# An expert layer on TensorE: hidden units on the partitions, and the first weights loaded tile by tile

**Trace summary.** The page is one execution under the profiler, slowest core; times in us unless marked ns, Lnnn a source line. Parts: engine busy times, 40 slices in busy tenths (PEclk is TensorE's granted clock), DMA queues, the critical chain, the costliest instruction groups (busy, mean ns, idle before and its releaser), DMA issues. The chain is left out here.

```text
span 1371.1 us, 20357 instructions
## 1 busy us (share of the span) xinstructions
PE 1279.4 (93%) x6154; PEld 735.9 (54%) x6155; DVE 727.4 (53%) x1621; ACT 429.6 (31%) x474; POOL 214.6 (16%) x426
## 2 busy tenths in 40 slices
PE   6999999987999999999999999989749999999996
PEld 3677676663444444444444434348626666666664
DVE  3265545445666666666666666608634444444442
ACT  1321221211355555555555555532121111111110
POOL 0011030202000000000000000000542333333332
PEclk8899999896999999999999999999659999999998
DMA  6112353131542442442442422046331111111110
GB/s 189 54 24 93 154 138 123 62 142 74 182 124 65 121 123 62 123 123 62 123 123 62 123 62 62 9 145 215 103 96 39 47 49 46 46 46 46 46 46 27
DMA packets 88692, 123.26 MB, mean 90 GB/s; under 512 B 44432, under 2 KB 64864, under 8 KB 88144
## 3 DMA queue, kind: packets, MB, share of 16 engines
q1 hardware_dynamic: 75952, 79.91, 20.3%
q0 software_dynamic: 11888, 39.74, 8.7%
q10 hardware_dynamic: 816, 3.15, 0.7%
HBM read 75.26 MB, written 44.06 MB: 87 GB/s over the span
## 5 line engine op out<-in xcount | busy, mean ns | idle before, releaser
L215 DVE TENSOR_REDUCE s_nmax<-h_ps_m 128x1 f32<-128x512 f32 x488 | 314.3, 686 | 178.3 <-PE h_ps_m L209 177.7
L929 ACT ACTIVATE h_expd<-h_ps_e 128x1024 f32<-128x1024 f32 x256 | 262.1, 1024 | 237.1 <-PE h_ps_e L947 232.3
L963 PE MATMUL h_ps_o<-h_expd,h_ones 128*32 128x512 f32 x1024 | 270.7, 604 | 0.0
L963 PE MATMUL h_ps_o<-h_expd,s_vh 128*32 128x512 f32 x1024 | 270.7, 604 | 0.0
L1590 PE MATMUL ps_y<-w,vals_t 128*128 x624 | 145.1, 386 | 0.0
L1571 PE MATMUL ps_h<-w,xs_c 128*128 x312 | 143.2, 602 | 0.7 <-DVE xs_c L1515 0.7
L1633 ACT ACTIVATE vals_t<-ps_h 128x1024 f32<-128x1024 f32 x39 | 40.0, 1024 | 290.2 <-DVE ps_h L1508 290.2
L578 PE MATMUL a_ps_v<-a_val,a_expd 128*128 128x257 f32 x512 | 123.4, 396 | 5.1 <-ACT a_expd L456 4.5
L1590 PEld LDWEIGHTS ps_y<-w,vals_t 128*128 128x128 f32 x624 | 115.3, 190 | 19.1
L578 PEld LDWEIGHTS a_ps_v<-a_val,a_expd 128*128 128x128 f32 x512 | 100.4, 198 | 26.1 <-ACT a_expd L456 6.5
L963 PEld LDWEIGHTS h_ps_o<-h_expd,s_vh 128*32 128x32 f32 x1024 | 38.8, 108 | 93.5 <-issue 93.2
(11 more groups left out here) (204 smaller groups left out, 1623.3 us busy)
## 6 DMA issues: line engine op xcount, KB each, us to landing
w<-in_w POOLq DMA_DIRECT2D x16, 1024.0 KB, 6.6
qk_scr<-a_head_hi SPq DMA_DIRECT2D x16, 512.0 KB, 2.6
qk_scr<-a_head_lo SPq DMA_DIRECT2D x16, 512.0 KB, 3.6
xs<-xs_scr SPq DMA_DIRECT2D x39, 128.5 KB, 2.1
a_x_t<-in_x_t POOLq DMA_DIRECT2D x4, 1024.0 KB, 10.1
r_scr<-a_res POOLq DMA_DIRECT2D x4, 1024.0 KB, 5.5
v_scr<-res SPq DMA_DIRECT2D x4, 1024.0 KB, 3.9
s_vh<-v_scr SPq DMA_DIRECT2D x32, 128.0 KB, 2.6
```

The lines of the kernel that those rows point to most:

```text
L215: self.nc.vector.tensor_reduce(self.nmax[k][:, nb, half:half + 1], ps_m[:, half, :], AX.X, ALU.max, negate=True).then_inc(self.v_max, 1)
L929: nc.scalar.activation(expd[:, m % RING, :], flat(ps_e[m % 2]), ACT.Exp, scale=SCALE).then_inc(a_exp, 1)
L963: mm = nc.tensor.matmul(ps_o[k][c:c + D, :], w, expd[:, m % RING, half * HALF:(half + 1) * HALF], start=(m == 0), stop=(m == NB - 1))
```

**Old kernel.**

| what | value |
|---|---|
| median of 3 runs (lowest to highest) | 1369.21 us (1366.96 to 1370.71) |
| profiled execution, its span | 1372.98 us, 1371.1 us |
| window 960 to 1031 us (output phase, start of the expert phase) | TensorE busy 42.76 us, granted clock 0.62, DMA 97 GB/s |
| window 1031 to 1360 us (tiles) | TensorE busy 326.99 of 329 us, granted clock 1.00, VectorE 134.12, ScalarE 38.93, GpSimd 118.32, DMA share 0.15, 45 GB/s |
| tile 0's first layer, L1571, at the start | 6.42 us, from 1022.26 us on |
| from its end to the first hidden turn | bias half 0.71 us, gelu 1.03 us |
| copy of the turned hidden tile, L1531 | 1225 ns, 39 times |
| one weight load of the first layer, L1571 | 194 ns mean |

**Task.**

```python
def expert_step(acc, inp):
    w1, bb1, w2, bb2, e = inp
    h = jax.nn.gelu(xt @ w1 + bb1, approximate=False)
    y = h @ w2 + bb2
    return (acc + y * (routes == e)[:, None].astype(y.dtype), None)
...
t = t + _L1_ffn_ref(_ln_t(t), ...)
```

**Change tried.** The first layer swaps its operands: blocks of 128 hidden units of the weights are loaded into the array, the turned tokens move through, and the hidden units come out on the partitions, as the second layer wants them. The hidden turns, their copy and the bias matmuls are gone. The first bias is one add for all eight blocks, by a table with units on the partitions; the second bias, spread to all partitions by DMA in the output phase, is added to the gathered residual rows. The first weights are no longer kept in SBUF: each tile's 1 MB comes by DMA into one of two buffers. The hidden tile and its PSUM have two buffers, and the loop takes two tiles per turn.

```diff
-                    pool.dma_start(keep["w1"][:, e], io["w1"][e].rearrange("(t p) m -> p t m", p=P)).then_inc(sems["w_in"], 16)
...
+                sp.dma_start(keep["b1_t"][:, :, :], io["b1_t"]).then_inc(sems["bias_in"], 16)
...
+                        sp.dma_start(keep["res0"][:, :, :], io["b2"].partition_broadcast(P)).then_inc(sems["bias_in"], 16)
...
+        w1_now = [keep["lnt"][:, :, :].rearrange("p t c -> p (t c)")[:, k * CT * H:(k + 1) * CT * H].rearrange("p (t h) -> p t h", h=H)
+                  for k in range(2)]
+        hid_t = [keep["vals_t"][:, k, :, :] for k in range(2)]
...
-                sp.wait_ge(padded, 16 * E)
                 sp.wait_ge(scattered, 16 * (TB - NB))
-                sp.wait_ge(last_scattered, 16 * NB)
-                sp.wait_ge(v_start, 1)
+                sp.wait_ge(v_experts, 1)
...
+                def weights(i, k, first=False):
+                    e = sp.value_load(texp_i[0:1, bass.ds(i, 1)], min_val=0, max_val=E - 1)
+                    if not first:
+                        sp.wait_ge(pe_hid, i - 1)
+                    sp.dma_start(w1_now[k], io["w1"][bass.ds(e, 1)].rearrange("o (t p) m -> p (o t) m", p=P)).then_inc(w1_in[k], 16)
+                def tokens(i):
                     sp.wait_ge(pe_xs, i)
                     sp.wait_ge(g_taken, i)
                     load(i)
+                weights(0, 0, first=True)
+                sp.wait_ge(padded, 16 * E)
+                sp.wait_ge(last_scattered, 16 * NB)
+                sp.wait_ge(v_start, 1)
+                load(0)
+                weights(1, 1, first=True)
+                tokens(1)
+                with sp.Fori(0, (TILES - 3) // 2) as p:
+                    for k in range(2):
+                        tokens(2 * p + 2 + k)
+                        weights(2 * p + 2 + k, k)
...
+                def biased(i, k):
+                    e = expert(i)
+                    dve.wait_ge(pe_hid, i + 1)
+                    blocks = flat(ps_h[k]).rearrange("p (k n) -> p k n", n=P)
+                    nc.vector.tensor_tensor(blocks, blocks,
+                                            b1_t[:, bass.ds(e, 1), :].rearrange("p o (k n) -> p (o k) n", n=1).to_broadcast([P, KC, P]),
+                                            ALU.add).then_inc(v_biased, 1)
...
+                    nc.vector.tensor_tensor(t_rows[:, :], t_rows[:, :], b2_all[:, bass.ds(e, 1), :].rearrange("p o n -> p (o n)"),
+                                            ALU.add).then_inc(v_rows, 1)
                     dve.wait_ge(pe_ys, i + 1)
...
+                def first_layer(i, k, nth, first=False):
+                    pe.wait_ge(w1_in[k], 16 * nth)
+                    if not first:
+                        pe.wait_ge(a_gelu, i - 1)
                     pe.wait_ge(v_xs, i + 1)
-                    for half in range(2):
-                        cols = slice(half * HALF, (half + 1) * HALF)
+                    for c in range(KC):
                         for t in range(CT):
-                            last = nc.tensor.matmul(ps_h[:, half, :], xs_c[:, t, :],
-                                                    w1[:, bass.ds(e, 1), t, cols].rearrange("p o n -> p (o n)"),
-                                                    start=(t == 0), stop=(t == CT - 1))
+                            last = nc.tensor.matmul(ps_h[k][:, c // 4, c % 4 * P:(c % 4 + 1) * P], w1_now[k][:, t, c * P:(c + 1) * P],
+                                                    xs_c[:, t, :], start=(t == 0), stop=(t == CT - 1))
+                    last.then_inc(pe_hid, 1)
-                def turn_hidden(i):
...
-                    nc.tensor.matmul(ps_y[:, 0:C], pick[:, :], bias_st[:, H:H + C], start=True, stop=False)
...
+                def tile(i, parity=0, nth=1, first=False, next_tile=True, ahead=True):
                     if next_tile:
+                        first_layer(i + 1, 1 - parity, nth, first)
                     if ahead:
                         tokens(i + 2)
+                    second_layer(i, parity, first)
...
+                    nc.scalar.activation(hid_t[k].rearrange("p k n -> p (k n)"), flat(ps_h[k]), ACT.Gelu).then_inc(a_gelu, 1)
```

More of the change, by code:

```diff
@@ L1041, in res_load @@
     sp.dma_start(keep[f"res{b % 2}"][:, :, :], io["r_scr"][b].rearrange("(j p) c -> p j c", p=P)).then_inc(sems[f"res_in{b % 2}"], 16)
-def bias_rows(keep):
-    return keep["res0"][:, :, :].rearrange("p j c -> p (j c)")[0:2 * E, 0:H + C]
-TABLE_CONSTS = (("expert_no", [P, E]), ("region", [P, E]), ("expert_of", [P, 1]), ("steps128", [P, TB]), ("tile_no", [P, TILES]))
+TABLE_CONSTS = (("expert_no", [P, E]), ("region", [P, E]), ("steps128", [P, TB]), ("tile_no", [P, TILES]))
 def rows_out(pool, io, keep, sems, b):
@@ L1102, in _ @@
                     sp.dma_start(keep[name][:, :], io[name]).then_inc(sems["table_in"], 16)
-                for name in ("bias_mask", "row_expert"):
-                    sp.dma_start(keep[name][:, :], io[name]).then_inc(sems["bias_in"], 16)
+                sp.dma_start(keep["b1_t"][:, :, :], io["b1_t"]).then_inc(sems["bias_in"], 16)
                 for b in range(B):
@@ L1306, in sem @@
             return ctx.enter_context(nc.semaphore(name))
-        w1, w2, prior = keep["w1"], keep["w2"], keep["prior"]
+        w2, prior = keep["w2"], keep["prior"]
         ident = keep["ident"]
[L1310 to L1314, removed]
+        expert_no, region, steps128, tile_no = (keep[n] for n, _ in TABLE_CONSTS)
+        b1_t, b2_all = keep["b1_t"], keep["res0"]
         count, ntile, end = sb("count", [P, E]), sb("ntile", [P, E]), sb("end", [P, E])
@@ L1321, in expert_phase @@
         texp, texp_i = sb("texp", [P, TILES]), sb("texp_i", [P, TILES], I32)
-        pick_all, pick = sb("pick_all", [2 * E, TILES]), sb("pick", [2 * E, P], F32R)
-        bias1 = keep["lnt"][:, :, :].rearrange("p t c -> p (t c)")[:, 0:E * H].rearrange("p (e h) -> p e h", h=H)
-        expert_pick = sb("expert_pick", [2 * E, E, P], F32R)
         xs, xs_c = sb("xs", [P, C + 1]), sb("xs_c", [P, CT, P])
-        flat_vals = keep["vals_t"][:, :, :, :].rearrange("p t j c -> p (t j c)")
-        hid, hid_c = flat_vals[:, 0:H], flat_vals[:, H:2 * H].rearrange("p (k n) -> p k n", n=P)
+        w1_now = [keep["lnt"][:, :, :].rearrange("p t c -> p (t c)")[:, k * CT * H:(k + 1) * CT * H].rearrange("p (t h) -> p t h", h=H)
+                  for k in range(2)]
+        hid_t = [keep["vals_t"][:, k, :, :] for k in range(2)]
         ys = sb("ys", [P, C])
@@ L1335, in expert_phase @@
         t_rows, pause = sb("t_rows", [P, C]), sb("pause", [P, 5])
-        ps_h, ps_t = ps("ps_h", [P, 2, HALF]), ps("ps_ht", [P, 2, HALF])
+        ps_h = [ps(f"ps_h{k}", [P, 2, HALF]) for k in range(2)]
         ps_x, ps_y = ps("ps_x", [P, HALF]), ps("ps_y", [P, HALF])
@@ L1345, in expert_phase, with tiles @@
         v_step, v_pad, v_start = sem("v_step2"), sem("v_pad"), sem("v_start")
[L1346 to L1350, removed]
+        w1_in = [sem(f"w1_in{k}") for k in range(2)]
+        v_experts, v_xs, v_biased, v_rows, v_ys = sem("v_experts"), sem("v_xs"), sem("v_biased"), sem("v_rows"), sem("v_ys")
+        pe_xs, pe_hid, pe_ys = sem("pe_xs"), sem("pe_hid"), sem("pe_ys")
         a_gelu = sem("a_gelu")
         all_consts = 16 * len(TABLE_CONSTS)
-        spread_from = [ps_h, ps_t]
+        def tiles(eng, tile):
+            tile(0, first=True)
+            with eng.Fori(0, (TILES - 3) // 2) as p:
+                tile(2 * p + 1, parity=1)
+                tile(2 * p + 2)
+            tile(TILES - 2, parity=1, ahead=False)
+            tile(TILES - 1, next_tile=False, ahead=False)
         with nc.Block() as block:
@@ L1376, in load @@
                     sp.dma_start(xs[:, :], io["xs_scr"][bass.ds(row, P), :]).then_inc(xs_in, 16)
-                load(0)
-                with sp.Fori(1, TILES) as i:
+                def weights(i, k, first=False):
[4 more added lines that the diff above has]
+                def tokens(i):
                     sp.wait_ge(pe_xs, i)
@@ L1383, in _ @@
                     load(i)
+                weights(0, 0, first=True)
[9 more added lines that the diff above has]
+                        weights(2 * p + 2 + k, k)
+                tokens(TILES - 1)
+                weights(TILES - 1, 0)
             @block.gpsimd
@@ L1460, in _ @@
                 nc.vector.tensor_copy(pad_pos[:, :], prior[:, TB, :]).then_inc(v_pad, 1)
[L1462 to L1465, removed]
                 step(nc.vector.tensor_tensor(count[:, :], prior[:, TB, :], region[:, :], ALU.subtract))
@@ L1484, in _ @@
                 step(nc.vector.tensor_scalar(texp[:, :], texp[:, :], float(E - 1), None, ALU.min))
-                st.did(nc.vector.tensor_scalar(pick_all[:, :], texp[0:2 * E, :], expert_of[0:2 * E, :], None, ALU.is_equal))
-                nc.vector.tensor_copy(texp_i[:, :], texp[:, :]).then_inc(v_pick_all, 1)
-                st.wait()
+                nc.vector.tensor_copy(texp_i[:, :], texp[:, :]).then_inc(v_experts, 1)
```

(107 more changed lines are left out.)

**Outcome.** The edit saved 3.3% of the run time.

The kernel takes 1323.87 us (1320.23 to 1326.94, 4 runs) against 1368.34 us (1366.96 to 1370.71, 4 runs) before: a ratio of 0.967, interval 0.964 to 0.970, 44.5 us less. The profiled execution took 1324.85 us, its span is 1323.0 us.

The account below looks back on a forecast made before the run. TensorE was taken to bound the expert tiles, 8.49 us each; 1.0 us less over 38 tiles gives 38 us, plus some 2 us at the ends, less 0.6 us at the start. Forecast 1333 us, range 1317 to 1355.

Parts of the forecast that it names:

- 38 us off the tiles: Expert phase: the tile goes from 8.49 to 7.5 us, 1.0 us less, over 38 tiles.
- A first layer of 32 small instructions takes 3.6 us: First layer of each tile: 32 instructions of 128 columns at an estimated 0.112 us each, where it was 8 of 512.
- The strongest way to slower: First layer: fp32 weight loads take 0.16 us each, layer 5.1 us, tile 9.0, kernel about 1385 us; slower had chance 0.12.
- The small bias matmul is worth 0.31 us a tile: TensorE, each tile: removing the second bias saves 0.31 us, part of 1.18 us removed with the hidden turns.
- worst case of 4.0 us for the first layer: First layer: up to 4.0 us if each instruction pays what the second layer pays above its columns; tile 7.9 us.
- The weights, 1 MB a tile, stay hidden: DMA per tile: new weights land in about 6.6 us, asked for well over one tile ahead, so should stay hidden.
- The gather through GpSimd has little slack: Row gather, result to new add: comes round in 6.2 to 7.2 us; if weights slow it, tile up to 8 us.
- The start and the end bring some 2 us, less 0.6: Tile 1 and last tile wait less, some 2 us saved; first layer at low clock gives back some 0.6 us.

**Why the prediction was right, and where its sizes were off.**

The main cause: TensorE's own time sets the tile, before and after, and the change took 1.24 us of it away (0.87 + 0.31 + 0.19 less 0.13). Before, 8.49 us were 0.87 hidden turns + 3.44 first layer + 0.22 token turns + 0.31 small bias matmul + 3.65 second layer; after, 7.25 us are 3.57 + 0.22 + 3.46. Putting eight hidden turns per tile back into the new kernel cost 33.1 us (1356.99 against 1323.87), the small matmul 19.6 us (1343.45), both 54.6 us (1378.51), which is more than the whole gain of 44.5 us; each of these differences is good to some 3 us, and in the traces the tile grew by 0.87, 0.50 and 1.37 us. Without the stream of weights the tile stayed at 7.25 us. The granted clock was 1.00 over the tiles in both kernels, so it has no part in this.

- **1333 us, between 1317 and 1355, likely faster.** Measured 1323.87. The mechanism held; the gain of 44.5 us was some 9 us larger than the 35 forecast. Of that, 3 us lie between the forecast and its own terms: 38 us off the tiles and 2 less 0.6 at the ends lead from 1369.2 to 1329.8 us, and nothing is named for the rest.
- **A first layer of 32 small instructions takes 3.6 us.** It takes 3.57. The estimate came from the router's matmuls at half the clock, 0.224 us each; at the full clock each new one comes 0.112 us after the last. In the Trainium skill, "TensorE: Matmul & The Clock Gate", section "LDWEIGHTS (loading the stationary operand)", a load's time goes by its columns P, as P / 1.2 ns; an estimate from this is 107 ns for 128 columns. The trace comes close with its 112 ns at the full clock, but load and matmul overlap there, so it doesn't show the load's time alone. At tile 0, where the clock was largely at its lower level of 1.2 GHz (granted 0.55 from 1021.6 to 1028.3 us), the 32 took 6.67 us, 0.208 each. In the runs with work put back the same 32 took 5.34 us at a granted clock of 0.70 and 6.77 us at 0.54.
- **The strongest way to slower: 0.16 us per weight load, since one is recorded with 0.19 us.** It failed. A load's record in the new first layer is still 195 ns long, but they come every 112 ns. A record's length includes what overlaps; only the distance between starts is a price.
- **The small bias matmul is worth 0.31 us a tile.** This is the term that was mis-sized: it was worth 0.50. Its own piece of the chain was 0.31 us, and it also lengthened the second layer behind it from 3.46 to 3.65 us, shown by putting it back alone. The 0.19 us are 7 us over the tiles, most of what the forecast fell short by. The profile before had a sign of it: the first layer streams 4096 columns (8 instructions of 512) in 3.44 us, the second as many (16 of 256) in 3.65. The prediction took this excess as something that each instruction pays, kept 3.65 us in the new tile, and drew its worst case of 4.0 us for the first layer from it. Most of it was the price of the small matmul ahead.
- **The weights, 1 MB a tile, stay hidden.** True for the tiles: a kernel without the stream had the same 7.25 us tile. They landed in 4.8 us, not the 6.6 of the loads before, and were asked for 8.1 us before their use (1044.00 for the first layer at 1052.12), so some 3 us were left: little more than one tile ahead, where the prediction had said well over one.
- **The gather through GpSimd has little slack, 6.2 to 7.2 us around.** It came round at the lower end: VectorE waited 1.1 us a tile for TensorE at the last add (40.1 us in 36 waits), so the circle takes about 6.1 us, and the chain of the last tile shows 6.20 us from one result add to the next. The gather's landing stayed at 2.8 us. An estimate from these: with less work on TensorE the gather would set the tile at about 6.2 us.
- **The start and the end bring some 2 us, less 0.6.** The steps named gave 0.9 us up to tile 1 and 0.8 us at the end, 1.7 net against 1.4. That this is so near is in part luck: the first layer at the low clock grew by 0.25 us (6.42 to 6.67) and not 0.6, and at the end the last tile's result waited some 2 us for its gathered rows. What was overlooked is a loss ahead of them: tile 0's weights, issued while the last token rows are being scattered, put the landing of that scatter off from 3.6 to 7.5 us, and tile 0's rows were asked for 2.7 us later. With the stream left out the scatter landed in 4.5 us and the rows were asked for 2.6 us sooner; in three runs that had the stream, with work put back on TensorE, the scatter took 6.3 to 7.1 us, so against the kernel before the loss is 1.4 to 2.7 us. In the Trainium skill, "DMA: Bandwidth & Descriptors", section "Issuing engines are not separate DMA queues", transfers started from different engines end up on the same 16 DMA engines and interleave. The trace agrees: those engines were 93% busy while GpSimd's scatter and SyncE's weights were both under way, against 33% during the scatter with the stream left out.

Not settled: why the small matmul keeps the next weight load from running ahead. The rows show that this load starts with its matmul instead of 0.11 us before, and that the small matmul's own load starts with it too; whether its type (fp32r between fp32) or its 16 rows do this was not tried.

**What to carry to other kernels.**

When TensorE is busy end to end, ask of every instruction whether a different operand order makes it needless: swapping stationary and moving gave the next layer its layout for 0.13 us and saved 0.87 us of turns. Price weight loads by the distance between starts in rows of the same shape, and a small odd matmul by what the next piece takes as well. An early load that nobody waits for yet can still be in the way, if the transfer that everyone waits for is on the DMA engines at that time. When one engine sets the pace, measure the circle that comes next: here the gather stood only 1.1 us behind.

**What was not expected of the hardware.**

A single 16-row fp32r matmul ahead of sixteen fp32 instructions cost 0.50 us, 0.19 of them in the instructions behind it. With 198 GB/s of DMA traffic over the tiles TensorE's pieces were as long (3.57 and 3.46 us) as with 54 GB/s, the stream of weights left out, and a gather of 128 rows landed in the same 2.8 us.
